# A vision transformer tower on one core: row numbers of results kept in a buffer of VectorE's own, and attention in four steps with four buffers

### What does this kernel compute?

```python
h = tok(x)                            # layer norm, 768 -> 256, layer norm; 36 tokens per image
qkv = (h @ w_qkv)                     # 16 heads of 16; half of them rotated
scores = q @ k.T * dh ** (-0.5) + decay + causal
out = softmax(scores) @ v @ w_o
h = layernorm(h + out)
# experts: 64, of which each token takes 6 (out of the best 4 of 8 groups)
shared = (silu(x @ sg_w.T) * (x @ su_w.T)) @ sd_w.T
topk_w, topk_i = top_k(masked sigmoid(x @ gate_w.T) + gate_bias, 6)
routed = sum over the 6: topk_w * ((silu(x @ eg_w.T) * (x @ eu_w.T)) @ ed_w.T)
h = layernorm(h + shared + routed)
```

### Which lines change?

In the expert stage act_out writes the row numbers into a new buffer of four slots, `kept_ids`, and no longer waits for the scatter. y_out now waits for the scatter of four blocks earlier, copies the two columns of row numbers from `kept_ids` to `ids2`, and then copies the results out of PSUM. In attention, `pr` and `ao` have four buffers instead of two, with as many store semaphores, and the transposes of the weights, their copies out of PSUM, the product with the values and the division each run one step later. Room for this is found by letting the expert stage's `xeT`, `sg`, `ae` and `aeT` lie in the memory of `pr`.

```diff
@@ -215,7 +215,7 @@
                  "f_pairs f_mm f_stats f_var f_rstd f_bias f_ready").split()
         S = {n: sem(n) for n in names}
         x_in, h_stored, v_stored = ([sem(f"{n}{u}") for u in range(A_SLOTS)] for n in ("x_in", "h_stored", "v_stored"))
-        vrep_in, a_stored = [sem(f"vrep_in{r}") for r in range(PAIRS)], [sem(f"a_stored{u}") for u in range(2)]
+        vrep_in, a_stored = [sem(f"vrep_in{r}") for r in range(PAIRS)], [sem(f"a_stored{u}") for u in range(4)]
         a_in, h_in = ([sem(f"{n}{u}") for u in range(2)] for n in ("a_in", "h_in"))
         o_stored, ys_in = ([sem(f"{n}{u}") for u in range(E_SLOTS)] for n in ("o_stored", "ys_in"))
         rows_sent = [sem(f"rows_sent{u}") for u in range(2)]
@@ -249,10 +249,10 @@
         assert _n <= SHARED_W
         sc = sb("sc", [P, 2, HEADS, SEQ])
         mx = sb("mx", [P, 2, HEADS])
-        pr = sb("pr", [P, 2, GROUPS * TRI * SEQ])
+        pr = sb("pr", [P, 4, GROUPS * TRI * SEQ])
         pT = sb("pT", [P, 2, GROUPS, P])
         si = sb("si", [P, 2, HEADS])
-        ao = sb("ao", [P, 2, D])
+        ao = sb("ao", [P, 4, D])
 
         ai = sb("ai", [P, 2, D])
         hi = sb("hi", [P, 2, D])
@@ -289,11 +289,11 @@
 
         moe, _n = carve(0, [W_SLOTS, 3 * D], "w n")
         xe = sb("xe", [P, RING, 2, ROW])
-        xeT = sb("xeT", [P, 2, 2, DC, P])
+        spent = pr[:, :, :].rearrange("p a n -> p (a n)")
+        xeT = spent[:, 0:4 * DC * P].rearrange("p (u a c k) -> p u a c k", u=2, a=2, c=DC)
+        kept_ids = sb("kept_ids", [P, RING, 2], U32)
         ids2 = sb("ids2", [P, RING, 2], U32)
-        sg = sb("sg", [P, 2, 2, INTER])
-        ae = sb("ae", [P, 2, 2, INTER])
-        aeT = sb("aeT", [P, 2, 2, P])
+        sg, ae, aeT = (spent[:, (4 * DC + 4 * k) * P:(4 * DC + 4 * k + 4) * P].rearrange("p (u a n) -> p u a n", u=2, a=2) for k in range(3))
         ye, _n = carve(_n, [RING, 2, D], "u a d")
         sha, _n = carve(_n, [2, 2, SHARED], "u a n")
         assert _n <= ARENA_W
@@ -380,13 +380,14 @@
             def store_a(t, n, u):
                 sp.wait_ge(S["attended"], t + 1)
                 for i in range(2):
-                    sp.dma_start(part_of(a_dram, 2 * t + i, SEQ), ao[64 * i:64 * i + SEQ, u % 2, :]).then_inc(a_stored[u % 2], 16)
+                    sp.dma_start(part_of(a_dram, 2 * t + i, SEQ), ao[64 * i:64 * i + SEQ, u % 4, :]).then_inc(a_stored[u % 4], 16)
 
 
             def load_c(t, n, u):
                 if isinstance(t, int) and t < 2:
-                    for k in range(2):
-                        sp.wait_ge(a_stored[k], 32 * -(-(t + 1) * P // (4 * SEQ)))
+                    pairs = -(-(t + 1) * P // (2 * SEQ))
+                    for k in range(min(4, pairs)):
+                        sp.wait_ge(a_stored[k], 32 * -(-(pairs - k) // 4))
                 wait(sp, S["a_turned"], t - 1)
                 sp.dma_start(ai[:, u, :], rows_of(a_dram, t)).then_inc(a_in[u], 16)
                 wait(sp, S["r_sum"], t - 1)
@@ -398,10 +399,10 @@
                     load_c(1, 0, 1)
                 store_a(t, n, u)
 
-            walk_pairs(sp, [(load_v, 0), (store_last, SETUP + 2), (set_pads, 0)])
+            walk_pairs(sp, [(load_v, 0), (store_last, SETUP + 3), (set_pads, 0)])
             sp.dma_start(sent[SPARE:SPARE + P, :], xe[:, 0, 0, :]).then_inc(S["pads_out"], 16)
-            for u in range(2):
-                sp.wait_ge(a_stored[u], 16 * 2 * CHUNKS * PAIRS // 2)
+            for u in range(4):
+                sp.wait_ge(a_stored[u], 16 * 2 * CHUNKS * PAIRS // 4)
 
             def load_rest(t, n, u):
                 if not isinstance(t, int) or t >= 2:
@@ -602,8 +603,8 @@
 
             def exps(t, n, u):
                 act.wait_ge(S["shifted"], t + 1)
-                wait(act, S["p_turned"], t - 1)
-                act.activation(pr[0:QP, u % 2, 0:HEADS * SEQ], sc[0:QP, u % 2, :, :], ACT.Exp).then_inc(S["exped"], 1)
+                wait(act, S["p_turned"], t - 3)
+                act.activation(pr[0:QP, u % 4, 0:HEADS * SEQ], sc[0:QP, u % 2, :, :], ACT.Exp).then_inc(S["exped"], 1)
 
             def pT_out(t, n, u):
                 act.wait_ge(S["p_turned"], t + 1)
@@ -613,7 +614,7 @@
                 act.activation(pT[0:TRI * SEQ, u % 2, 4:GROUPS, 0:QP], banks[3][0:TRI * SEQ, 0:(GROUPS - 4) * QP].rearrange("p (g q) -> p g q", g=GROUPS - 4),
                                ACT.Copy).then_inc(S["pT_out"], 1)
 
-            walk_pairs(act, [(spread_k, 0), (pT_out, SETUP + 1), (exps, SETUP)], tail)
+            walk_pairs(act, [(spread_k, 0), (pT_out, SETUP + 2), (exps, SETUP)], tail)
 
 
             def aT_out(t, n, u):
@@ -810,12 +811,12 @@
                 dve.wait_ge(S["pv_mm"], t + 1)
                 dve.reciprocal(si[0:QP, u % 2, :], o[:, :, DH]).then_inc(S["sum_inv"], 1)
                 dve.wait_ge(S["sum_inv"], t + 1)
-                wait(dve, a_stored[u % 2], 32 * (n * PAIRS + u // 2))
-                dve.tensor_tensor(ao[0:QP, u % 2, :].rearrange("p (h d) -> p h d", h=HEADS), o[:, :, 0:DH],
+                wait(dve, a_stored[u % 4], 32 * (n * 2 + u // 4))
+                dve.tensor_tensor(ao[0:QP, u % 4, :].rearrange("p (h d) -> p h d", h=HEADS), o[:, :, 0:DH],
                                   si[0:QP, u % 2, :].rearrange("p (h a) -> p h a", a=1).to_broadcast([QP, HEADS, DH]),
                                   ALU.mult).then_inc(S["attended"], 1)
 
-            walk_pairs(dve, [(soft, SETUP), (rotate, 0), (divide, SETUP + 2)], tail)
+            walk_pairs(dve, [(soft, SETUP), (rotate, 0), (divide, SETUP + 3)], tail)
 
 
             def r_sum(t, n, u):
@@ -1025,12 +1026,12 @@
             def act_out(s, v, u):
                 dve.wait_ge(S["silu"], s + 1)
                 wait(dve, S["act_turned"], s - 1)
-                wait(dve, y_sent[u], 32 * v)
+                wait(dve, S["y_ready"], s - RING + 1)
                 for i in range(2):
                     n = 2 * s + i
                     least = lowest[:, n:n + 1] if isinstance(s, int) else lowest[:, bass.ds(n, 1)]
                     k = 2 * u + i
-                    dve.tensor_scalar(ids2[:, u, i:i + 1], xe[:, u, i, D + 1:D + 2].bitcast(U32), least, const["spare"][:, k:k + 1], ALU.max, ALU.min)
+                    dve.tensor_scalar(kept_ids[:, u, i:i + 1], xe[:, u, i, D + 1:D + 2].bitcast(U32), least, const["spare"][:, k:k + 1], ALU.max, ALU.min)
                 for i in range(2):
                     last = dve.scalar_tensor_tensor(out=ae[:, u % 2, i, :], in0=sg[:, u % 2, i, :], scalar=xe[:, u, i, D:D + 1],
                                                     in1=banks[2 + u % 2][:, (2 * i + 1) * INTER:(2 * i + 2) * INTER], op0=ALU.mult, op1=ALU.mult)
@@ -1038,6 +1039,8 @@
 
             def y_out(s, v, u):
                 dve.wait_ge(S["down_mm"], s + 1)
+                wait(dve, y_sent[u], 32 * v)
+                dve.tensor_copy(ids2[:, u, :], kept_ids[:, u, :])
                 dve.tensor_copy(ye[:, u, :, :].rearrange("p a d -> p (a d)"), banks[6 + u % 2][:, :]).then_inc(S["y_ready"], 1)
 
             walk(dve, BLOCKS, [(act_out, 1), (y_out, 3)], RING)
@@ -1151,7 +1154,7 @@
                 for g in range(GROUPS):
                     w = TRI * SEQ
                     b, k = (2, g) if g < 4 else (3, g - 4)
-                    last = pe.transpose(banks[b][0:w, k * QP:(k + 1) * QP], pr[0:QP, u % 2, g * TRI * SEQ:g * TRI * SEQ + w], ident[0:QP, 0:QP])
+                    last = pe.transpose(banks[b][0:w, k * QP:(k + 1) * QP], pr[0:QP, u % 4, g * TRI * SEQ:g * TRI * SEQ + w], ident[0:QP, 0:QP])
                 last.then_inc(S["p_turned"], 1)
 
             def attend(t, n, u):
@@ -1169,7 +1172,7 @@
                                          start=True, stop=True)
                 last.then_inc(S["pv_mm"], 1)
 
-            walk_pairs(pe, [(scores, SETUP), (project_qk, 0), (turn, SETUP + 1), (attend, SETUP + 2)], tail)
+            walk_pairs(pe, [(scores, SETUP), (project_qk, 0), (turn, SETUP + 2), (attend, SETUP + 3)], tail)
 
 
             pe.wait_ge(S["late_in"], 16 * 4)
```

### Where does the old version spend its time?

The page is one execution under the profiler, slowest core; times in us unless marked ns, Lnnn a source line. Parts: engine busy times, 40 slices in busy tenths (PEclk is TensorE's granted clock), DMA queues, the critical chain, the costliest instruction groups (busy, mean ns, idle before and its releaser), DMA issues.

```text
span 792.8 us, 18293 instructions
## 1 busy us (share of the span) xinstructions
PE 653.5 (82%) x4468; PEld 535.0 (67%) x4469; DVE 454.5 (57%) x1542; ACT 321.8 (41%) x670; POOL 427.0 (54%) x495
## 2 busy tenths in 40 slices
PE   5899978999986777766635989999899999997485
PEld 4687856777764666656414767878787778886354
DVE  4776455887865877877651334434444444444375
ACT  2333344555543776675402333333333333332022
POOL 2555525666660577777750445555455555566231
PEclk9999999999988989998856999999999999999699
DMA  7444216565532243332224566676666655553795
GB/s 232 150 134 139 93 57 172 161 158 146 145 107 89 95 135 125 122 131 93 104 84 113 155 214 195 185 232 187 193 191 226 183 172 164 162 159 113 267 388 200
DMA packets 83224, 126.28 MB, mean 159 GB/s; under 512 B 13296, under 2 KB 64752, under 8 KB 83184
## 3 DMA queue, kind: packets, MB, share of 16 engines
q1 hardware_dynamic: 64560, 84.24, 36.1%
q0 software_dynamic: 13440, 36.83, 12.6%
q10 hardware_dynamic: 5184, 4.72, 1.7%
HBM read 127.14 MB, written 54.83 MB: 230 GB/s over the span
## 4 chain that ended last, share of the span: by engine, by line
issue 31%; POOL 19%; DMA 18%; DVE 14%; PE 8%; ACT 3%; SPq 1%; DVEq 1%; POOLq 1%; ACTq 0%
DMA expert_rows<-shared,ids 15%; POOL shared L504 5%; POOL rs L475 4%; POOL expert_rows L534 4%; DVE shared L1041 3%; POOL dispatched_rows L524 3%; PE bank L1220 3%; DVE ae L1035 3%; ACT dsp L649 2%; POOL sc L512 2%; DVE ids L1033 1%; POOL shared L486 1%; POOL shared L488 1%; DMA shared<-v_rows 1%; PE bank L1228 1%
## 5 line engine op out<-in xcount | busy, mean ns | idle before, releaser
L534 POOL DMA_INDIRECT expert_rows<-shared,ids x172 | 165.3, 961 | 159.8 <-DVE shared L1041 118.7
L1276 PE MATMUL bank<-shared,xeT 128*128 x688 | 164.1, 382 | 0.0
L1033 DVE TENSOR_SCALAR ids<-xe,lowest,cst 128x1 uint32<-128x1 uint32 x172 | 39.1, 269 | 178.1 <-DMA expert_rows<-shared,ids 157.7
L1276 PEld LDWEIGHTS bank<-shared,xeT 128*128 128x128 f32 x688 | 124.7, 191 | 14.0
L524 POOL DMA_INDIRECT dispatched_rows<-dsp,desti x108 | 107.0, 991 | 31.8 <-issue 30.9
L475 POOL TENSOR_TENSOR rs<-ve,minus_half 128x1 f32<-128x1 f32 x72 | 48.2, 677 | 99.9 <-DVE ve L728 99.3
L658 ACT ACTIVATE xeT<-bank 128x512 f32<-128x512 f32 x86 | 51.3, 597 | 102.8 <-PE bank L1254 100.9
L1292 PE MATMUL bank<-shared,aeT 128*128 x344 | 89.5, 383 | 0.0
L664 ACT ACTIVATE sg<-bank 128x256 f32<-128x256 f32 x86 | 33.0, 383 | 99.7 <-PE bank L1276 98.6
L1254 PE MATMUL bank<-cst,xe 128*128 128x128 f32 x344 | 52.9, 277 | 13.0 <-DMA xe<-dispatched_rows 12.7
L512 POOL TENSOR_TENSOR sc<-sc,mx 100x576 f32<-100x576 f32 x32 | 37.3, 1166 | 47.3 <-DVE mx L806 47.3
(11 more groups left out here) (168 smaller groups left out, 1224.0 us busy)
## 6 DMA issues: line engine op xcount, KB each, us to landing
shared<-w_moe SPq DMA_DIRECT2D x172, 384.0 KB
xe<-dispatched_rows SPq DMA_DIRECT2D x172, 129.0 KB
shared<-expert_rows SPq DMA_DIRECT2D x18, 768.0 KB, 6.0
dispatched_rows<-xe SPq DMA_DIRECT2D x65, 129.0 KB, 2.7
shared<-patches SPq DMA_DIRECT2D x18, 384.0 KB, 3.1
shared<-v_rows SPq DMA_DIRECT2D x96, 72.0 KB
expert_rows<-shared,ids POOLq DMA_INDIRECT x172
h_rows<-shared SPq DMA_DIRECT2D x18, 128.0 KB, 1.7
```

The lines of the kernel that those rows point to most:

```text
L534: pool.indirect_dma_start(ys, bass.IndirectOffsetOnAxis(ap=ids2[:, u, i:i + 1], axis=0), ye[:, u, i, :], None).then_inc(y_sent[u], 16)
L1276: last = pe.matmul(banks[2 + u % 2][:, i * 2 * INTER:(i + 1) * 2 * INTER], xeT[:, u % 2, i, c, :], w[:, c * 2 * INTER:(c + 1) * 2 * INTER] ...
```

### How long did it take before?

| what | before |
|---|---|
| time, median of 3 runs | 800.45 us (800.01 to 803.64) |
| the profiled execution: its own time, its span | 794.65 us, 792.8 us |
| TensorE matmuls busy | 653.5 us (82%) |
| VectorE busy | 454.5 us (57%) |
| GpSimd busy | 427.0 us (54%) |
| ScalarE busy | 321.8 us (41%) |
| moved by DMA | 126.28 MB, mean 159 GB/s |

### What happened to the run time?

The kernel now needs 3.2% less time.

The changed kernel takes 776.47 us (median; 773.5 to 777.2) against 800.23 us (798.78 to 803.64): 0.968 of the time before, 95% interval 0.964 to 0.973. In microseconds that is 23.8 less; 781 us with 771 to 793 was forecast.

A forecast was written before the change was run, and what follows sets the result against it. The prediction held that TensorE sets the pace in both changed stages. From 800.45 us it took 13 us for the expert stage and 6 us for attention, giving 781 us, range 771 to 793.

The forecast's parts named there:

- The expert term: Expert stage: TensorE's 14.7 us of waits for activations go nearly all, 2 us of other waits return, 13 us gained.
- full pace: Expert stage: a block not held by a late scatter was taken to need 3.39 us.
- The attention term: Attention: a later step removes at most 10 us of waits for the exponential; neighbouring waits take some back, 6 us gained.
- off the path: Attention: VectorE's 2.2 us of waits for the store of ao were said not to set the time.
- fewer gaps in attention: Attention: TensorE's granted clock is below full, so fewer gaps may give a little more; no size given.
- The rival, slower through fuller queues: Expert stage: fuller queues return the wait in y_out, attention gains nothing; about 802 us, chance of slower 0.03.

### Why was the prediction right, and where its reasons were wrong?

**The main cause.** VectorE's wait for the scatter of four blocks earlier stood ahead of the activations of every block. It set the pace of the expert stage, and moving it is the larger part of the gain. With the expert half of the change alone (the row numbers in a buffer of their own, the wait moved into y_out) the kernel took 783.56 us against 801.45, 17.9 us less. With the wait put back into act_out, and all else of the change kept, it took 797.29 us instead of 776.47. TensorE's wait for the activations is 14.7 us before, 0.4 us after, and 15.3 us with the wait put back. The smaller part of the gain, 7 to 10 us, comes from the four buffers of `ao` in attention.

**Why four slots were too few.** The prediction took the wait as one that TensorE mostly hides, and got its price from TensorE's idle time. The trace shows more. VectorE works through its list in order, and in each step it makes act_out of block s and then y_out of block s - 2. So the results of s - 2 are not copied, and not scattered, before the scatter of s - 4 has landed: a loop of two blocks, whatever the four slots allow. The timeline of the kernel before shows one long turn of it:

```profile
563.54 0.68 DVE L1041 COPY shared<-bank 128x512 f32<-128x512 f32 x1
...
565.06 0.96 POOL L534 DMA_INDIRECT expert_rows<-shared,ids  x1 [1.55 <-DVE shared L1041]
...
566.33 0.96 POOL L534 DMA_INDIRECT expert_rows<-shared,ids  x1 [0.31 <-issue]
...
572.48 0.68 DVE L1041 COPY shared<-bank 128x512 f32<-128x512 f32 x1
...
```

The copy at 563.54 is scattered by the two instructions that end at 567.29. Only when it has landed does act_out run, at 571.59, after 4.80 us in which VectorE did nothing, and behind it the copy of two blocks later at 572.48: 8.94 us for two blocks, for which TensorE alone needs 6.50 (twice the 3.25 us of the changed kernel). Over the stage before, 302.5 us for 86 blocks are 7.03 us for two; after, 288.4 us are 6.71. With the wait in y_out a result waits for the scatter of four blocks earlier, and the activations of a block no longer wait for one.

The Trainium skill says on its page "DMA: Bandwidth & Descriptors", section "Rules for kernel authors", that a transfer is to be issued early and its semaphore waited on late. The trace agrees: the same wait cost 15.3 us of TensorE's time ahead of the activations and none that shows ahead of the copy.

**The expert term.** The prediction put the expert stage at 13 us: TensorE's waits for the activations gone, 2 us of other waits come back. That is right in size against the trace (14.1 us between first and last projection) and low against the runs (17.9 us with the expert half alone; the traces do not show where the difference lies). Within it two steps were off. TensorE's waits of 14.7 us did go, but those for rows came up by more than the 2 us allowed for them, as the waits of TensorE in the changed kernel's expert stage show:

```profile
PE bank L1257 <- DMA xe<-dispatched_rows: 6.2, 9, 1.2
PE bank L1287 <- DVE pr L1036: 0.4, 1, 0.4
```

The waits for rows were 0.3 us before, so 5.9 came back. Against that stand 5.2 us of busy time that the prediction did not see, by the windows of the expert stage, before and after (window; length; busy us of PE, PEld, DVE, ACT, POOL; clock; DMA share; GB/s):

```profile
426.70:729.60 302.90, 287.34 (x1542) 242.40 (x1540) 134.22 (x429) 109.61 (x257) 160.40 (x167) 1.00 0.59 181
```

```profile
422.20:711.00 288.80, 282.17 (x1541) 243.25 (x1540) 140.32 (x514) 107.57 (x257) 159.97 (x167) 1.00 0.61 190
```

The matmuls are the same in number, and the busy time is 287.34 against 282.17 us at the same clock. The likely reading, not tested by itself, is that short waits lie inside what counts as busy; a block that the prediction took to be at full pace (3.39 us) takes 3.25 us after the change.

**The attention term.** The prediction counted 6 us. The size was near (7.1 us from the expert half alone to the whole change, 9.8 us with the attention half alone), the cause was wrong, so that the nearness is luck: the 10 us of waits for the exponential from which it was reckoned, twice those of half the pairs, were 5.9 us over the whole stage. The prediction gave the gain to the later step, which lets the exponential end before the transposes need it, and said that VectorE's wait for the stores of `ao` lies off the path. It is the other way round. With attention's steps as before the change and the four buffers kept, the kernel took 777.02 us against 776.47, a difference inside the intervals. With the four buffers of `ao` alone beside the expert half it took 777.70 us; with the four of `pr` alone, 786.05 us on the same chip (0.982 of the time before), where the expert half by itself gave 783.56 on another (0.977). What `pr` and the step add on top is inside the intervals (0.974 of the time before with `ao` alone, 0.969 to 0.978, against 0.968 for the whole change, 0.964 to 0.973), so that a few us of it cannot be excluded; the profiled executions show none (attention 120.7 and 120.5 us, the expert stage 288.4 us in both).

The step that failed was one of reading: the rows of the kernel before were taken from 180 to 260 us, where VectorE's waits for the stores came to 2.2 us. Over the whole stage they were 8.4 us, and the costly one stands at the start of attention. With the expert half alone, and two buffers of `ao`:

```profile
133.36 2.27 SPq L384 DMA_DIRECT2D attended_rows<-ao  x2
...
137.91 0.42 DVE L815 TENSOR_TENSOR ao<-bank,si 100x256 f32<-100x256 f32 x1 [6.35 <-DMA attended_rows<-ao]
...
139.32 1.23 PE L1146 MATMUL bank<-acc,qT 64*64 64x144 f32 x16 [3.95 <-DVE sc L802]
...
```

The first division started at 125.22 us, its store was issued at 133.36, and the third division waited 6.35 us for the buffer. VectorE started nothing else meanwhile, so adding the bias to the scores of the next pair waited behind the division (138.25 us), and TensorE idled 3.95 us, until that addition had read the PSUM banks that its next scores needed. In the kernel before, the same place cost 5.05 us on VectorE and 2.66 on TensorE. The store was late because SyncE's queue puts it behind the loads of values and the writes of zero rows, which it issued from 122.61 to 133.36 us with hardly a gap: in the changed kernel it is no earlier (135.83 us, for a division at 128.19), but with four buffers nobody waits for it there. With the four buffers of `ao` added to the expert half, the fifth division starts 26.4 us after the first scores instead of 33.8; 7.4 of the 10.5 us by which attention is shorter there (131.2 to 120.7 us) are gained by then. It is the place of these waits that counts, not their sum: in the changed kernel VectorE still waits 7.0 us for the stores, against 8.4 before, but late in the stage, and TensorE's wait for VectorE at the scores is gone.

The prediction's remark that fewer gaps in attention may give back some clock came true at the same place: from 130 to 150 us the mean granted clock was 0.91 of full before and 1.00 after.

**The rival, slower through fuller queues.** The prediction's strongest way to a slower kernel was that a faster expert stage fills the DMA queues, and that the wait then comes back in y_out. It did not come. The share of the DMA engines in the expert stage rose from 0.59 to 0.61, and the wait in y_out held TensorE nowhere that the trace shows: its only waits in the stage are those for rows and 0.4 us for activations, and VectorE's list of waits has none for the scatter.

### What carries over to other kernels?

Ask of every wait on an in-order engine what else stands behind it: here four slots acted like two, because the copy that feeds a scatter stood behind a wait for the scatter two blocks older; move such a wait to the last instruction that needs it, and pay for it with a small buffer. Look at a wait over the whole stage, its start above all, before calling it off the path: the costliest wait for a store stood at the start of attention, outside the window that was read. When a change has a reordering and more buffers in it, try the buffers alone.

### What did the runs show of the hardware?

- In the kernel before, a scatter of two times 128 rows of 1 KB took 1.72 us for one block (563.51 to 565.23) and 4.30 us for the next (567.29 to 571.59), from the end of its second instruction on GpSimd to the first instruction that had waited for it. The Trainium skill, "DMA: Bandwidth & Descriptors", section "Anatomy of one DMA — SWDGE (gpsimd) path", gives a transfer of this kind about 2.0 us and its bytes at 436 GB/s, which makes an estimate of 2.3 us for the 128 KB of the second instruction; the measured ones lie on both sides of it, with weights and rows loading at the same time.
- SyncE's queue needs about 3.0 us only to issue the seven transfers of one pair of images (the stores at 137.87, 140.87 and 143.88 us with the expert half alone), against 3.8 us that a pair takes in the changed kernel (120.5 us for 32). So once it is late, it catches up slowly.
- From 130 to 150 us the mean granted clock was 0.83 of full with the expert half alone and 1.00 with the four buffers of `ao` added. With the expert half alone the clock was 1.00 from 130 to 136 us, then TensorE idled 3.95 us, and from 140 to 142 us the clock was 0.50, the lower of its two levels (1.2 of 2.4 GHz); from 146 us it was 1.00 again. The 16 score matmuls behind the idle time took 1.23 us, where 16 such in the changed kernel, at 128.35 us and a granted clock of 1.00, took 0.71 us. So the wait was paid for a second time in clock. The other two kernels with two buffers of `ao` show the same fall from 140 to 142 us (0.56 in the kernel before, 0.50 with the four of `pr`); every kernel with four stayed at 1.00 from 130 to 150 us.
